# After attention: the last block projected from undivided numerators, and a new order of the closing stages

## The diff under test

The last block is no longer divided before its projection. Its numerators are copied out of PSUM (head 0 by ScalarE, head 1 by VectorE, plus the row of sums of head 1 by ScalarE), each head is projected by itself, the sums are turned to one token per partition by eight products with one column each, VectorE inverts 128 x 8 of them, and eight multiply-adds of 128 x 128 scale each head's projection into `attn`. The work of chunk 3 now starts right behind attention. The order of the tail is a list by hand (`after`) instead of one built from durations. The bias of the hidden layer is split into two parts of which one product of type float32r (ones by two filled rows) replaces the float32 product with a row of ones. `mix` moves from GpSimd to VectorE, `x1` of chunks 2 and 3 from GpSimd to ScalarE. The out product of chunk 2 comes one round sooner (round 29 of 32), and with it that chunk's norms.

```diff
@@ -56,31 +56,30 @@
                     14: [("value", p + 1, 0)], 16: [("keys_queries", p + 1, 3)], 18: [("out", p, 0)],
                     24: [("value", p + 1, 1)], 26: [("out", p, 1)], 31: [("out", p, 2)]}.get(r, [])
         return {15: [("out", p, 0)], 22: [("out", p, 1)], 24: [("zT", 0)], 26: [("const",)], 27: [("zT", 1)],
-                30: [("out", p, 2)]}.get(r, [])
-
-    stages = (("out", 9), ("attn", 8), ("attn_moments", 12), ("attn_rstd", 15), ("x1_shifted", 11),
-              ("z_moments", 12), ("z_rstd", 15), ("z_norm", 11), ("zT", 9), ("z_copy", 6),
-              ("gate_i", 8), ("gate_g", 8), ("gate_f", 8), ("h_z", 1), ("mix", 13), ("c", 8), ("x1", 1), ("h", 9),
-              ("h_moments", 12), ("h_rstd", 15), ("h_norm", 14), ("y", 8))
+                29: [("out", p, 2)]}.get(r, [])
 
 
     in_rounds = {21: (("attn_moments", 0),), 22: (("x1_shifted", 0), ("z_moments", 0)), 23: (("z_norm", 0),),
                  24: (("attn_moments", 1),), 25: (("x1_shifted", 1), ("z_moments", 1)), 26: (("z_norm", 1),),
-                 30: (("attn_moments", 2),), 31: (("x1_shifted", 2), ("z_moments", 2))}
+                 27: (("bias_rows", 0),), 29: (("attn_moments", 2),),
+                 30: (("x1_shifted", 2), ("z_moments", 2), ("shift", 2)), 31: (("z_norm", 2),)}
+
+
+
+    after = (
+        (("gate_i", 0), ("gate_g", 24), ("gate_f", 32), ("h_z", 50), ("mix", 61), ("c", 68), ("h", 88),
+         ("h_moments", 108), ("h_rstd", 122), ("h_norm", 139), ("y", 150)),
+        (("gate_g", 41), ("gate_i", 70), ("mix", 101), ("gate_f", 106), ("h_z", 123), ("c", 132), ("h", 145),
+         ("h_moments", 164), ("h_rstd", 178), ("h_norm", 192), ("y", 211)),
+        (("x1", 20), ("zT", 62), ("z_copy", 69), ("gate_i", 79), ("gate_f", 98), ("gate_g", 115), ("mix", 157),
+         ("h_z", 173), ("c", 176), ("h", 194), ("h_moments", 218), ("h_rstd", 232), ("h_norm", 247), ("y", 258)),
+        (("numerators", -5), ("sums", 9), ("out", 15), ("recips", 16), ("attn", 25), ("attn_moments", 49),
+         ("attn_rstd", 63), ("x1_shifted", 77), ("shift", 88), ("z_moments", 89), ("z_rstd", 102), ("z_norm", 121),
+         ("x1", 133), ("zT", 136), ("z_copy", 144), ("gate_g", 155), ("gate_i", 164), ("mix", 184), ("gate_f", 185),
+         ("c", 203), ("h_z", 204), ("h", 216), ("h_moments", 235), ("h_rstd", 248), ("h_norm", 265), ("y", 276)))
 
     def tail(self):
-        begins = (("gate_i", 0), ("gate_i", 10), ("z_norm", -5), ("out", 75))
-        names = [stage for stage, _ in self.stages]
-        items = [(-1, 0, "normalise"), (0, 1, "normalise")]
-        for c, (begin, at) in enumerate(begins):
-            for stage, lasts in self.stages[names.index(begin):]:
-                if stage == "x1" and c < 2:
-                    continue
-                if stage == "h_moments" and c < 3:
-
-                    at = max(at, (104, 142, 168)[c])
-                items.append((at, c, stage))
-                at += lasts
+        items = [(at, c, stage) for c, stages in enumerate(self.after) for stage, at in stages]
         return [(stage, c) for _, c, stage in sorted(items)]
 
 
@@ -159,17 +158,20 @@
         attn_moments = sb("attn_moments", [P, T, 2])
         attn_rstd = sb("attn_rstd", [P, T])
         attn_shift = sb("attn_shift", [P, T])
+        minus_shift = sb("minus_shift", [P, T])
         gate_bias = sb("gate_bias", [P, 3])
         var_eps = sb("var_eps", [P, T])
         minus_half = sb("minus_half", [P, 4])
 
         y_sb = xn
-        bo_row, ones_row = ffn[0:1, 8 * P:8 * P + CH], ffn[0:1, 8 * P + CH:8 * P + CH + P]
+        bo_row = ffn[0:1, 8 * P:8 * P + CH]
         forget = probs[:, :, :].rearrange("p a c -> p (a c)")
         take = values_full[:, :, :].rearrange("p a c -> p (a c)")
         fresh = heads_out
         new_c = attn
 
+        bias_rows = max_rows[0]
+
         ps = ctx.enter_context(nc.psum_tensor("ps", [P, 8, CH], F32))
         SC, PV = 0, 2
 
@@ -186,7 +188,18 @@
         def bank(c, second):
             return ps[:, (0, 4, 6, 2)[c] + second, :]
 
-        OUT, ZT, GATE, HID = 0, 1, (0, 0, 1), 1
+
+        SUMS = 6
+
+        def gate_bank(stage, c):
+
+            if stage == "gate_f" and c == 3:
+                return bank(1, 0)
+            return bank(c, 1 if stage == "gate_g" else 0)
+
+        def hidden_bank(c):
+
+            return bank(c, 1) if c < 3 else bank(0, 0)
 
         x_in = [sem(f"x{c}_in") for c in range(4)]
         x_again_in, ident_in_sem, vec_in = sem("x_again_in"), sem("ident_in"), sem("vec_in")
@@ -215,7 +228,10 @@
         XLN, ALN, ZLN, HLN = range(4)
 
         out_full, attn_ready, x1_shifted = sem("out_full"), sem("attn_ready"), sem("x1_shifted")
-        shift_ready = sem("shift_ready")
+        last_numer, last_head, sums_full = sem("last_numer"), sem("last_head"), sem("sums_full")
+        last_recips, attn_part = sem("last_recips"), sem("attn_part")
+        bias_hi, bias_lo = sem("bias_hi"), sem("bias_lo")
+        shift_ready, minus_ready = sem("shift_ready"), sem("minus_ready")
         x1_ready, z_turned, zT_ready = sem("x1_ready"), sem("z_turned"), sem("zT_ready")
         gate_full, gates_ready, mixed, c_ready = sem("gate_full"), sem("gates_ready"), sem("mixed"), sem("c_ready")
         h_full, h_ready = sem("h_full"), sem("h_ready")
@@ -374,15 +390,8 @@
             rstd_of(ZLN, 2)
 
             for stage, c in tail:
-                cols = slice(c * CH, (c + 1) * CH)
                 if stage in ("attn_rstd", "z_rstd", "h_rstd"):
                     rstd_of({"attn_rstd": ALN, "z_rstd": ZLN, "h_rstd": HLN}[stage], c)
-                elif stage == "x1":
-                    x1_of(c)
-                elif stage == "mix":
-                    pool.wait_ge(gates_ready, gate_number("gate_g", c) + 1)
-                    nc.gpsimd.tensor_tensor(take[:, cols], take[:, cols], fresh[:, cols],
-                                            ALU.mult).then_inc(mixed, 1)
 
 
         @block.scalar
@@ -449,6 +458,11 @@
                 if 2 * q + 4 < STEPS:
                     exp(2 * q + 4)
                     cast(2 * q + 4)
+                if p == LAST and r == 25:
+
+                    act.wait_ge(scores_ready, 2 * T * (BLOCKS - 1))
+                    act.wait_ge(ffn_in, 16)
+                    nc.scalar.copy(bias_rows[0:1, :], bo_row).then_inc(bias_hi, 1)
                 if r % 8 == 7 and q + 1 < ROUNDS:
                     k = q // 8
                     act.wait_ge(pv_done, 4 * q + 4)
@@ -457,19 +471,33 @@
                     nc.scalar.copy(numer[0:DH + 1, 0:CH], ps[0:DH + 1, PV, :]).then_inc(numer_ready[0], 1)
             for stage, c in tail:
                 cols = slice(c * CH, (c + 1) * CH)
-                if stage == "z_copy":
+                if stage == "numerators":
+
+                    act.wait_ge(half_done, 1)
+                    act.wait_ge(heads_ready, 2 * BLOCKS - 2)
+                    nc.scalar.copy(numer[0:DH + 1, 0:CH], ps[0:DH + 1, PV, :]).then_inc(last_numer, 1)
+                    act.wait_ge(pv_done, 2 * STEPS)
+                    nc.scalar.copy(numer[DH:DH + 1, CH:2 * CH], ps[DH:DH + 1, PV + 1, :]).then_inc(last_numer, 1)
+                elif stage == "x1":
+                    act.wait_ge(minus_ready, c - 1)
+                    act.wait_ge(normed[ZLN], c + 1)
+                    for t in range(4 * c, 4 * c + 4):
+                        ins = nc.scalar.activation(x_sb[:, t, :], x_sb[:, t, :], ACT.Identity,
+                                                   bias=minus_shift[:, t:t + 1])
+                    ins.then_inc(x1_ready, 1)
+                elif stage == "z_copy":
                     act.wait_ge(z_turned, c - 1)
-                    nc.scalar.copy(xnT[:, cols], bank(c, ZT)).then_inc(zT_ready, 1)
+                    nc.scalar.copy(xnT[:, cols], bank(c, 1)).then_inc(zT_ready, 1)
                 elif stage in ("gate_f", "gate_i", "gate_g"):
                     j = ("gate_f", "gate_i", "gate_g").index(stage)
                     act.wait_ge(aux_free, full(("const",)))
                     act.wait_ge(gate_full, gate_number(stage, c) + 1)
-                    nc.scalar.activation((forget, take, fresh)[j][:, cols], bank(c, GATE[j]),
+                    nc.scalar.activation((forget, take, fresh)[j][:, cols], gate_bank(stage, c),
                                          ACT.Tanh if stage == "gate_g" else ACT.Sigmoid,
                                          bias=gate_bias[:, j:j + 1]).then_inc(gates_ready, 1)
                 elif stage == "h":
                     act.wait_ge(h_full, c + 1)
-                    nc.scalar.activation(h_sb[:, cols], bank(c, HID), ACT.Tanh).then_inc(h_ready, 1)
+                    nc.scalar.activation(h_sb[:, cols], hidden_bank(c), ACT.Tanh).then_inc(h_ready, 1)
 
 
         @block.vector
@@ -569,26 +597,33 @@
 
             def after_attention(stage, c):
                 cols, tiles = slice(c * CH, (c + 1) * CH), slice(4 * c, 4 * c + 4)
```

(110 more changed lines are left out.)

## What the kernel has to compute

```python
x = x + layernorm(attention(layernorm(x)))      # 16 heads of 64, softmax, output projection and bias
z = layernorm(x)
f = sigmoid(z @ wf.T + c0 @ uf.T + bf)          # c0 is one row for all tokens
i = sigmoid(z @ wi.T + c0 @ ui.T + bi)
g = tanh(z @ wc.T + c0 @ uc.T + bc)
c = f * c0 + i * g
h = tanh(z @ wo.T + c @ uo.T + bo)
x = x + layernorm(h)
```

## The kernel as it stood

| | |
|---|---|
| time, median of 3 runs | 1522.33 us (1521.87 to 1522.74) |
| profiled execution, its own time | 1523.26 us |
| its span in the trace | 1521.3 us |
| TensorE (PE) busy | 1469.7 us, 97% |
| VectorE (DVE) busy | 1387.4 us, 91% |
| ScalarE (ACT) busy | 1146.7 us, 75% |
| GpSimd (POOL) busy | 185.2 us, 12% |
| mean granted TensorE clock | 0.984 |

### One profiled run, no edit

One profiled execution on the slowest core, in us unless ns is written; L12 is line 12 of the kernel. 1 busy time (PEld: TensorE's weight loads), 2 busy tenths in 40 slices (PEclk: granted clock), 3 DMA queues, 4 the chain that ended last, 5 costly groups with the idle time before them and its releaser, 6 DMA issues.

```text
span 1521.3 us, 31112 instructions
## 1 busy us (share of the span) xinstructions
PE 1469.7 (97%) x12673; PEld 1271.4 (84%) x12673; DVE 1387.4 (91%) x1483; ACT 1146.7 (75%) x1161; POOL 185.2 (12%) x139
## 2 busy tenths in 40 slices
PE   5799999999999999999999999999999999999985
PEld 3488898888889899888988899888888889888753
DVE  7799999999999999999999999999999999999765
ACT  1487877878788777878777787887788787787861
POOL 3100110001100111001100011001110011000333
PEclk8799999999999999999999999999999999999997
DMA  1002222022222211222220222221112222222110
GB/s 40 8 1 9 8 16 8 4 8 9 15 9 11 7 11 7 9 10 9 16 8 4 8 9 15 9 11 6 13 6 9 10 9 9 18 48 8 7 6 28
DMA packets 19550, 17.26 MB, mean 11 GB/s; under 512 B 10128, under 2 KB 15760, under 8 KB 19408
## 3 DMA queue, kind: packets, MB, share of 16 engines
q1 hardware_dynamic: 19408, 15.28, 19.3%
HBM read 5.71 MB, written 1.05 MB: 4 GB/s over the span
## 4 chain that ended last, share of the span: by engine, by line
PE 94%; DVE 3%; issue 1%; ACT 1%; DMA 0%; POOL 0%; SPq 0%; POOLq 0%; DVEq 0%; ACTq 0%
PE ps L715 46%; PE ps L688 31%; PE ps L757 7%; PE ps L836 6%; PE ps L902 1%; DVE chunk_max L633 1%; PE ps L787 1%; DVE chunk_max L523 1%; PE ps L794 0%; DVE stats L479 0%; ACT probs L404 0%; PE ps L675 0%; PE ps L925 0%; PE ps L922 0%; DMA x_first<-in_x_dram 0%
## 5 line engine op out<-in xcount | busy, mean ns | idle before, releaser
L544 DVE TENSOR_TENSOR probs_lo<-probs,probs_hi 128x1024 fp32r<-128x1024 f32 x512 | 646.8, 1264 | 71.3 <-ACT probs_hi L411 61.3
L404 ACT ACTIVATE probs<-ps 128x1024 f32<-128x1024 f32 x512 | 525.8, 1027 | 244.3 <-PE ps L688 239.8
L523 DVE TENSOR_REDUCE chunk_max<-ps 128x2 f32<-128x1024 f32 x496 | 603.1, 1217 | 3.1 <-PE ps L757 2.9
L411 ACT CAST probs_hi<-probs 128x1024 fp32r<-128x1024 f32 x512 | 537.7, 1050 | 16.3
L688 PE MATMUL ps<-staged 64*128 64x512 f32 x3072 | 480.4, 404 | 4.9 <-ACT probs L404 4.9
L715 PE MATMUL ps<-probs_hi,values_hi 64*128 64x512 f32 x2040 | 457.8, 405 | 0.5 <-ACT numer L457 0.4
L715 PE MATMUL ps<-probs_hi,values_lo 64*65 64x512 f32 x2040 | 444.0, 390 | 0.0
L715 PE MATMUL ps<-probs_lo,values_hi 64*128 64x512 f32 x2040 | 443.7, 390 | 0.0
L688 PEld LDWEIGHTS ps<-staged 64*128 64x128 f32 x3072 | 322.8, 186 | 49.7 <-ACT probs L404 14.7
L715 PEld LDWEIGHTS ps<-probs_lo,values_hi 64*128 64x128 f32 x2040 | 233.7, 185 | 57.0 <-issue 0.2
L715 PEld LDWEIGHTS ps<-probs_hi,values_hi 64*128 64x128 f32 x2040 | 232.7, 185 | 23.5 <-issue 5.2
(11 more groups left out here) (86 smaller groups left out, 482.7 us busy)
## 6 DMA issues: line engine op xcount, KB each, us to landing
recip<-recip SPq DMA_DIRECT2D x31, 256.0 KB, 11.1
wp<-in_w_pair_dram SPq DMA_DIRECT2D x8, 257.0 KB, 2.7
x_first<-in_x_dram SPq DMA_DIRECT2D x4, 256.0 KB, 4.3
max_rows<-minus_max SPq DMA_DIRECT2D x64, 2.0 KB
out_dram<-xn SPq DMA_DIRECT2D x4, 256.0 KB, 2.3
ffn<-in_w_ffn_dram SPq DMA_DIRECT2D x1, 832.0 KB, 13.8
wo<-in_w_out_dram SPq DMA_DIRECT2D x8, 64.0 KB, 1.8
sums<-numer SPq DMA_DIRECT2D x31, 4.0 KB, 2.0
```

What stands on the lines that cost most here:

```text
L404: nc.scalar.activation(probs[:, g % 2, :].rearrange("p (b c) -> p b c", c=CH), ps[:, SC:SC + 2, :], ACT.Exp, scale=SCALE).then_inc(probs_r ...
L411: nc.scalar.copy(probs_hi[:, g % 4, :], probs[:, g % 2, :]).then_inc(hi_ready, 1)
L523: nc.vector.tensor_reduce(chunk_max[:, k % 2, :, t, c], ps[:, a:a + 2, :], AX.X, ALU.max).then_inc(aux_free, 2)
L544: nc.vector.tensor_tensor(probs_lo[:, g % 4, :], probs[:, g % 2, :], probs_hi[:, g % 4, :].bitcast(F32), ALU.subtract).then_inc(lo_ready, 1)
```

## On the chip

Change in run time: -1.3%.

| | before | after |
|---|---|---|
| time, median | 1522.10 us | 1502.77 us (1501.82 to 1504.14) |
| span of the profiled execution | 1521.3 us | 1501.2 us |
| TensorE busy | 1469.7 us | 1463.5 us |
| VectorE busy | 1387.4 us | 1385.3 us |
| ScalarE busy | 1146.7 us | 1151.0 us |

The kernel is 19.3 us faster: ratio 0.9873, 95% interval 0.9856 to 0.9890. The busy times hardly differ; what changed is when the work is done.

The account below looks back on a forecast made before the run. TensorE bounds the kernel up to the last product with the values, then chunk 3's serial chain does. A start 19 us sooner less 2 us of waits gives 17 us gained: 1505.3 us, range 1500 to 1512.

Parts of the forecast that it names:

- TensorE's queue held the chain back: Chunk 3's projection starts only at 1492.9 us because it stands in TensorE's queue behind work of chunks 0 to 2.
- about 19 us would be won at the start: After attention: chunk 3's first statistics start near 1475.7 us instead of 1494.7 us, 19 us sooner.
- The terms of that start: Up to chunk 3's statistics: copy 0.7, eight one-column products 1.1, projection 1.06, eight multiply-adds 2.8, handovers some 0.5 us.
- The 2 us charged for work that now runs beside the chain: Tail: work of chunks 0 to 2 beside chunk 3's chain, on VectorE and TensorE, adds 2 us of waits.
- The step that the last chunk's gates would keep the lower clock: Tail, TensorE: chunk 3's gates stay at the lower clock they had, six instructions in 4.37 us.
- attention would end where it ended: Up to the last product with the values TensorE sets the pace; attention still ends at 1469.5 us.
- The bias product: Hidden layer, TensorE: the bias product falls from 1.05 us to roughly a quarter, four times.
- The other side: Tail: TensorE's lower clock and mutual waits double every stage, the 17 us are lost, about 1526 us; slower given 0.03.

## Review

### Why the prediction was right, and where its steps were off

The main cause of the outcome: the output projection of the last chunk, which opens a serial chain of norms, gates and hidden layer, no longer stands behind the other chunks' work in TensorE's queue and no longer waits for a division, and VectorE is free for it sooner. The chain's first statistics begin 6.6 us behind the end of attention instead of 25.25 us, 18.7 us sooner, and the kernel took 1502.8 us instead of 1522.1 us.

- **That TensorE's queue held the chain back** was right, and was shown. With all of the change kept but the last chunk listed behind the others' hidden products, the kernel took 1520.6 us: the gain was gone. With only the place in the list changed in the old kernel it took 1514.4 us, 7.2 us less than the 1521.6 us of the old kernel on the same chip.
- **That about 19 us would be won at the start** was right (18.7), and three causes share it. With only the place in the list changed the start came 17.1 us behind attention instead of 25.25: 8.2 us. With all of the change but the division put back, and the list fitted to it, the start came 13.8 us behind attention and the time was 1511.7 us. So up to 7.2 us came from leaving the numerators undivided (some 1.5 us of them because in that run the projection stood behind gate products once the division was done). The 3.3 us between those two runs (17.1 and 13.8) were put at nothing in the forecast: the out product that comes a round sooner was no part of its sum. VectorE has to finish chunk 2's norm before it turns to the last block. In the old kernel, and with only the place in the list changed, it began the division 5.4 us behind the end of attention:

```profile
1474.90 3.36 DVE L580 RECIPROCAL recip<-ps 64x512 f32<-64x512 f32 x1
```

  With chunk 2's out product and norms a round sooner it was free 2.3 us behind it, 3.1 us sooner. The earlier norms were not run by themselves, so that they hold nearly all of the 3.3 us is a reading of the traces.
- **The terms of that start** were partly mis-sized. The forecast counted copy 0.7, turned sums 1.1, projection 1.06, multiply-adds 2.8 and handovers 0.5 us, in a row. The row behind the turned sums has six instructions in 0.83 us, which are three float32 products and not six, so eight products should have been 2.2 us. In the trace they took 1.94 us but ended before the copy on VectorE did, so they are off the chain. That copy itself began 2.35 us behind the end of attention, because VectorE had first to wait for GpSimd's inverse root and finish chunk 2's norm; this wait was not in the forecast. The multiply-adds took 2.16 us: the mean of 348 ns is the length of one, and the next begins before it ends, as that row's own busy time of 1.1 us for four shows. The errors nearly cancel: 6.6 us against 6.2, and that is luck.
- **The 2 us charged for work that now runs beside the chain** were too many. From the first statistics to the end it took 27.05 us against 26.57 before, 0.5 us more. Waits did come: chunk 3's cell state waited 1.1 us behind another chunk's norm on VectorE, and from the start of the statistics to the end of GpSimd's inverse root it took 3.55 us against 2.73. Part of it was won back by the clock (the step on the gates below).
- **The step that the last chunk's gates would keep the lower clock** failed. Before, TensorE had stood idle for 9.9 us ahead of the products that turn chunk 3 for its gates, and six gate instructions behind them took 4.37 us. The timeline of the old kernel, and its busy times in the stretch that holds them, with a granted clock of 0.56, near the lower level of 1.2 GHz:

```profile
1503.87 1.11 PE L675 MATMUL ps<-ident,xn 128*128 128x128 f32 x4 [9.90 <-DVE xn L490]
```

```profile
core 0: us, PE busy (x) PEld busy (x) DVE busy (x) ACT busy (x) POOL busy (x), PEclk, DMA share, GB/s
...
1500.00:1510.00 10.00, 5.45 (x10) 2.35 (x10) 8.35 (x36) 1.96 (x3) 4.14 (x6) 0.56 0.24 70
```

  After, the other chunks' gates and hidden products surround them; the first four took 1.98 us and the other two 1.02 us:

```profile
core 0: us, PE busy (x) PEld busy (x) DVE busy (x) ACT busy (x) POOL busy (x), PEclk, DMA share, GB/s
...
1480.00:1490.00 10.00, 9.57 (x49) 6.44 (x49) 8.61 (x35) 6.38 (x13) 5.25 (x6) 1.00 0.10 29
1490.00:1501.20 11.20, 2.22 (x17) 1.83 (x15) 8.19 (x32) 1.17 (x2) 2.53 (x4) 0.69 0.25 71
```

  These are the new kernel's busy times by stretch. The granted clock is 1.00, the level of 2.4 GHz, in the stretch that holds chunk 3's gates, and 0.69 in the last stretch, where TensorE is busy for 2.22 of 11.2 us. When the last chunk was listed late again, TensorE was idle for 10 us ahead of its gates, the granted clock over them was 0.62, and six instructions took 5.50 us.
- **That attention would end where it ended** missed by 1.9 us (1467.6 against 1469.5 us), but not by the change: 2.25 us of it stood in the trace before the first changed instruction, and the rounds that the change touches became 0.35 us longer.
- **The bias product** was forecast at a quarter of 1.05 us, and no use was made of that in the sum. It took 0.24 us where it stood on a chain. It is worth something only together with the early start: with the float32 bias, the mixing and the shifts put back into the new kernel, it took 1507.4 us, 4.6 us more, and TensorE became the chain from 1481 to 1497 us. With the late start the same lighter parts did nothing that can be measured (1520.6 us against 1521.6).
- **The other side**, a tail in which the lower clock and mutual waits double every stage, did not come about: the granted clock was 1.00 up to 1490 us, and the stages behind the start took 27.05 us. Its price of 1526 us did not follow from its own terms either; 26.6 us doubled behind a start at 1475.7 us would have ended at 1528.9 us.

As ratios to the old kernel the kernels run 0.9951 (order alone, 1514.4 us), 0.9926 (all but the undivided numerators, list fitted, 1511.7 us), 0.9909 (all but the new bias product, mixing and shifts, 1507.4 us) and 0.9873 (the whole change, 1502.8 us). The start tells the causes better than the time does: from the first to the third of these it came 10.5 us sooner (17.1 to 6.6 us), but the time fell by 7.0 us only, as the stages behind it took 30.9 us instead of 28.9.

### What to carry to other kernels

When engines walk one list in order, the first stage of the longest serial chain belongs as early in each queue as its inputs allow, and work without followers behind it. Read how far that stage begins behind the event that makes its input ready (here the projection: 23.4 us behind the end of attention before, 3.1 us after), rather than the busy shares, which hardly moved. See also what the engine that has to take up that stage is still busy with. Divide late: one sum per token costs little to invert once the tokens lie on partitions (128 x 8 inverted in 0.21 us against twice 3.36 us for 64 x 512). Once the chain starts early, price the lighter work beside it anew, since it may then stand on the path.

### What the runs showed of the hardware

GpSimd's tiny instructions can last as long as VectorE's big ones. The timeline of both engines in the kernel after:

```profile
1487.31 0.72 DVE L655 SCALAR_TENSOR_TENSOR attn<-probs,vec,values_full 128x512 f32<-128x512 f32 x1
1487.95 0.68 DVE L646 TENSOR_TENSOR values_full<-values_full,heads_out 128x512 f32<-128x512 f32 x1
...
1487.48 1.24 POOL L314 TENSOR_SCALAR var_eps<-moments 128x4 f32<-128x4 f32 x1 [3.92 <-DVE moments L511]
```

An addition on 128 x 4 elements, which takes 0.23 us elsewhere in this trace, lasted 1.24 us and ended at 1488.72 us, 0.09 us behind VectorE's instruction on two SBUF inputs (1488.63 us). The Trainium skill, "SBUF — State Buffer", section "SBUF: two separate sides", says that a VectorE instruction with two SBUF inputs and a GpSimd instruction that reads SBUF exclude each other on a shared pair of ports for the whole instruction; these lengths agree with it. The profile's lengths on GpSimd are rough, but the starts say the same: the next GpSimd instruction began 1.32 us after this one, against 0.31 us where VectorE had no such instruction (1482.11 and 1482.42 us). On chunk 3's chain it cost 0.8 us: its first pair of such instructions took 0.57 and 1.51 us while VectorE mixed and made a cell state, against 0.23 and 1.04 us before, and 0.23 and 1.04 us again with the mixing put back on GpSimd. There VectorE paid: its four scalings for chunk 3, which began 0.13 us behind GpSimd's mixing of 1.28 us, took 2.08 us against 1.14.
